# Attention of a two-layer mixer: a second PSUM bank for the outputs, one bank less for the late key scores

## What was changed

The outputs alternate between banks 4 and 5 by group, and a group waits for the one two before it instead of the one before it. The late keys give bank 5 up and have bank 2 alone; their scores wait for the exponentials of the tile before instead of the tile two before. The early keys keep banks 6 and 7.

```diff
         def key_bank(j, t):
-            return 6 + t % 2 if j < EARLY else (2, 5)[t % 2]
+            return 6 + t % 2 if j < EARLY else 2
...
                     n = j * T + t
                     if t == 0:
                         pe.wait_ge(k_loaded[j % 2], i * 32 + (j // 2 + 1) * 16)
-                    if n >= 2:
-                        pe.wait_ge(k_exp, i * NT + (n - 1))
+                    if j < EARLY:
+                        if n >= 2:
+                            pe.wait_ge(k_exp, i * NT + (n - 1))
+                    else:
+                        pe.wait_ge(k_exp, i * NT + n)
                     scores(k_stack[j % 2], t, key_bank(j, t)).then_inc(ks_summed, 1)
...
-                            if t % OUT_TILES == 0 and group >= 1:
-                                pe.wait_ge(o_ready, i * NOG + group)
+                            if t % OUT_TILES == 0 and group >= 2:
+                                pe.wait_ge(o_ready, i * NOG + (group - 1))
                             pe.wait_ge(qpT_ready, i * NT + (b * T + t + 1))
                             for h in range(2):
                                 at = (t % OUT_TILES * 2 + h) * VW
                                 for a in range(2):
-                                    last = nc.tensor.matmul(m.ps[0:P, 4, at:at + VW],
+                                    last = nc.tensor.matmul(m.ps[0:P, 4 + group % 2, at:at + VW],
...
-                                ov = m.ps[0:P, 4, 0:n * 2 * VW].rearrange("p (t h c) -> p t h c", h=2, c=VW)
+                                ov = m.ps[0:P, 4 + group % 2, 0:n * 2 * VW].rearrange("p (t h c) -> p t h c", h=2, c=VW)
```

## The computation

```python
def softmax_kernel(data, proj, is_query, eps=0.0001):
    data_dash = einsum('bhnd,md->bhnm', data * normalizer, proj)
    diag = sum(data ** 2, axis=-1, keepdims=True) * 0.5 * normalizer ** 2
    m = max over the features (query), or over nodes and features (key)
    return ratio * (exp(data_dash - diag - m) + eps)
for i in range(2):
    y = layernorm(x, ln1_g[i], ln1_b[i])
    q, k, v = y @ Wq[i] + bq[i], y @ Wk[i] + bk[i], y @ Wv[i] + bv[i]   # 8 heads
    qp, kp = softmax_kernel(q, proj[i], True), softmax_kernel(k, proj[i], False)
    d_inv = 1.0 / einsum('bhnm,bhm->bhn', qp, kp.sum(axis=2))
    ctx = einsum('bhnm,bhnd->bhmd', kp, v)
    o = einsum('bhmd,bhnm,bhn->bhnd', ctx, qp, d_inv)
    x = x + o @ Wo[i] + bo[i]
    y = layernorm(x, ln2_g[i], ln2_b[i])
    x = x + gelu(y @ W1[i] + b1[i]) @ W2[i] + b2[i]
```

## Where the time went without the edit

| | |
|---|---|
| median of 3 runs | 2227.69 us |
| lowest, highest | 2220.57, 2233.27 us |
| the profiled execution's own time | 2227.69 us |
| its span | 2225.9 us |
| TensorE busy | 1960.4 us (88%) |
| TensorE weight loads | 1607.9 us (72%) |
| VectorE busy | 891.4 us (40%) |
| ScalarE busy | 607.0 us (27%) |
| mean granted clock of TensorE | 0.931 |

### Profiler output for the unedited kernel

One profiled execution on the slowest core, in us unless ns is written; L12 is line 12 of the kernel. 1 busy time (PEld: TensorE's weight loads), 2 busy tenths in 40 slices (PEclk: granted clock), 3 DMA queues, 4 the chain that ended last, 5 costly groups with the idle time before them and its releaser, 6 DMA issues. The chain is left out here.

```text
span 2225.9 us, 28867 instructions
## 1 busy us (share of the span) xinstructions
PE 1960.4 (88%) x9764; PEld 1607.9 (72%) x9765; DVE 891.4 (40%) x1745; ACT 607.0 (27%) x1113; POOL 592.4 (27%) x408
## 2 busy tenths in 40 slices
PE   0767998999999989998989989999799898899992
PEld 0444656888888867776979977788688798778881
DVE  8777612111111134444134446422532353462237
ACT  5722102111111111104234552112142364331110
POOL 3000213232323123206312003433262300063332
PEclk9999898999999999998787899999888798999996
DMA  2010402121311285226621100111164111001111
GB/s 52 1 48 0 153 0 81 72 104 71 104 71 66 94 284 165 95 86 164 169 73 40 46 20 1 39 38 39 55 166 131 47 43 62 1 29 48 39 47 46
DMA packets 75221, 160.62 MB, mean 72 GB/s; under 512 B 9616, under 2 KB 24500, under 8 KB 73306
## 3 DMA queue, kind: packets, MB, share of 16 engines
q1 hardware_dynamic: 75092, 158.92, 22.3%
HBM read 103.30 MB, written 55.59 MB: 71 GB/s over the span
## 5 line engine op out<-in xcount | busy, mean ns | idle before, releaser
L561 PE MATMUL ps<-yT,wslot 128*128 128x500 f32 (+1 forms) x576 | 210.3, 365 | 13.4 <-POOL wslot L1706 4.8
L563 PE MATMUL ps<-yT,wslot 128*128 128x500 f32 (+1 forms) x576 | 206.8, 359 | 0.0
L562 PE MATMUL ps<-yT,wslot 128*128 128x500 f32 (+1 forms) x576 | 206.8, 359 | 0.0
L787 PE MATMUL ps<-g,adj 125*125 125x512 f32 x800 | 191.3, 402 | 16.9 <-issue 16.9
L787 PEld LDWEIGHTS ps<-g,adj 125*125 125x125 f32 x800 | 151.4, 190 | 56.8 <-issue 18.2
L1706 POOL TENSOR_TENSOR wslot<-mix_landing,wslot 128x2048 fp32r<-128x2048 f32 x24 | 110.9, 4622 | 213.3 <-ACT wslot L1389 213.3
L1710 POOL TENSOR_TENSOR hidT<-qpT,hidT 128x500 fp32r<-128x500 f32 (+1 forms) x96 | 104.4, 1090 | 197.9 <-DVE hidT L1544 197.9
L358 PE MATMUL ps<-key_hot,row_hot 125*125 125x500 bf16 x430 | 106.4, 388 | 46.0 <-DVE key_hot L328 35.8
L561 PE MATMUL ps<-parts,w 128*128 128x500 f32 (+1 forms) x384 | 136.4, 355 | 6.2 <-DVE bl L904 6.2
L1440 ACT ACTIVATE qpT<-ps,layer_cols 128x500 f32<-128x500 f32 (+1 forms) x96 | 58.2, 609 | 287.7 <-PE ps L563 243.0
L562 PE MATMUL ps<-parts,w 128*128 128x500 f32 (+1 forms) x384 | 136.3, 355 | 0.0
(11 more groups left out here) (262 smaller groups left out, 3822.4 us busy)
## 6 DMA issues: line engine op xcount, KB each, us to landing
mix_landing<-in_L_mix_W SPq DMA_DIRECT2D x16, 1024.0 KB, 5.1
qk_dram<-qk_parts SPq DMA_DIRECT2D x128, 125.0 KB, 2.4
g_dram<-staged SPq DMA_DIRECT2D x40, 256.0 KB, 2.0
u_dram<-staged SPq DMA_DIRECT2D x40, 256.0 KB, 2.0
g_in<-g_dram SPq DMA_DIRECT2D x40, 256.0 KB, 3.6
u_in<-u_dram SPq DMA_DIRECT2D x40, 256.0 KB, 2.7
k_stack<-qk_dram SPq DMA_DIRECT2D x8, 1250.0 KB, 6.2
q_stack<-qk_dram SPq DMA_DIRECT2D x8, 1250.0 KB, 8.2
```

The costliest lines, as they stand in the source:

```text
L561: nc.tensor.matmul(out, lhs_high, rhs_high, start=first, stop=False)
L562: nc.tensor.matmul(out, lhs_high, rhs_low, start=False, stop=False)
L563: return nc.tensor.matmul(out, lhs_low, rhs_high, start=False, stop=last)
L787: last = nc.tensor.matmul(m.ps[0:P, t % 2, :], counts if exact else counts.bitcast(F32), part if exact else part.bitcast(F32), start=(s == ...
```

## A guess before measuring

The prediction took TensorE to bound the attention part, so waits added or removed there change the time directly. Its terms, +22 - 7.5 = +14.5 us, gave 2242 us, with a range of 2231 to 2252 us.

## Timing with the edit

Slower: a run takes 0.7% more time than it did.

The change makes the kernel slower: the median goes from 2227.69 to 2243.09 us (19 runs each), a ratio of 1.007 with a 95% interval of 1.0055 to 1.0086. The profiled execution took 2245.74 us, with a span of 2243.9 us, 18.0 us longer than before.

A forecast was written before the change was run, and what follows sets the result against it.

The forecast's parts named there:

- two terms: Attention blocks: +22 us for late key scores waiting on one bank, -7.5 us for output waits removed by two banks.
- The gain from the second output bank: All eight attention blocks: one 1.0 us wait each for the previous output group goes, 8.0 us, counted as 7.5 us.
- The cost per wait: Blocks 0 and 1: late key scores wait for the previous tile's exponentials, starting about 1.3 us later, read after step 6.
- The later steps of a block: Blocks 0 and 1 of each layer: steps 5, 7 and 9 pay 1.3 us each, 3.9 us per block.
- The start of a block: Blocks 0 and 1 of each layer: steps 1 to 3 cost an estimated 2.7 us, older query exponential waits falling into it.
- The 4 us taken off for stretches at the 1.2 GHz level: Late-key blocks: in slow-clock stretches scores come late enough by themselves, so 26 us of added waits becomes 22 us.
- TensorE's busy time: Attention part: the forecast sum counted waits added and taken off, with no term for a change in busy time.
- The key term: Blocks 0 and 1 of both layers: one bank for late keys adds 6.6 us per block, 26 us, cut to 22 us.
- the output term: All eight attention blocks: the second output bank takes off 7.5 us of the 8.0 us of waits.
- The clock: Late-key blocks: idle time lifts the granted clock from 0.86 to 0.96, giving back a tenth of 160 us, near 2226 us.

## Afterwards

### Why the prediction was right, and where its parts were off

The prediction was 2242 us, from 2231 to 2252, slower at 65%; the kernel took 2243.09 us, against 2227.69 before. Its two terms and their signs were right. That the total came within 1.1 us is in part luck, as its smaller terms were off in opposite directions.

**The main cause.** An attention block has 12 steps, and in blocks 0 and 1 of each layer each of the first ten, steps 0 to 9, also makes the key scores of one tile ("late" keys). TensorE bounds these blocks and works in order. With one bank in place of two for the late key scores, the scores of a tile must wait until ScalarE's exponentials of the tile before have read the bank, and that wait stands ahead of transposes and output products that are ready. The trace shows TensorE's waits for key exponentials rising from 14.5 to 41.6 us. That it is this half of the change was shown by making it alone: the kernel with one bank for the late keys and the outputs as before took 2256.63 us against 2228.69 us, a ratio of 1.0116 (1.0097 to 1.0136). That most of the cost lies in the place of the wait was shown by moving the key scores behind the output products, with the whole change otherwise kept: 2226.36 us, ratio 0.9986 (0.9967 to 1.0004), with 16.1 us of those waits (the same move with two banks for the keys was not run).

**The gain from the second output bank, taken as 7.5 us: right within the noise.** The prediction read eight waits of 1.0 us for VectorE to read an output group, and expected the time to fall by nearly all of that. The eight waits went. With the fourth output group of each block in a bank of its own, and the keys' banks untouched, the kernel took 2219.23 us against 2228.69 us, a ratio of 0.9952 (0.9932 to 0.9972); 7.5 us would be 0.9966, inside the interval. The part that was feared to come back, in the next block's wait for query exponentials, was 2.4 us.

**The cost per wait, 1.3 us: right.** It was read from when the exponentials of step 6 ended and when the scores of step 7 started. After the change the same pair starts 1.28 us further apart.

**The later steps of a block: right.** The prediction had a wait at steps 5, 7 and 9, 15.6 us in the four blocks. The trace has exactly these, twelve in all, 14.5 us.

**The start of a block: too large.** The prediction took 2.7 us a block, 10.8 us in four, for steps 1 to 3, already less the older waits for query exponentials. The trace has two new waits a block, at steps 1 and 2, 12.7 us in all, and some 3 us of that is one delay in layer two, behind a VectorE operation of 4.53 us. Against them stand 8.2 us of waits for query exponentials that blocks 0 and 1 had before and have no more. That leaves 4.5 us.

**The 4 us taken off for stretches at the 1.2 GHz level: right in kind, and not that large where it can be seen.** In block 1 of layer one the scores of step 3 came in such a stretch, and the exponentials were done by then. The kernel with one bank for the keys and the outputs as before ran the same steps at full clock and waited 1.10 and 0.23 us at steps 2 and 3, where the changed kernel waited 0.73 and 0.00 us: the stretch saved 0.6 us in this block. The two misses cancel: 27.1 us of new waits less 8.2 us is 18.9 us in blocks 0 and 1, and with 2.0 us of query waits that came back in blocks 2 and 3 the net is 20.9 us, where 22 us were predicted.

**TensorE's busy time, put at nothing: too small.** The same stretches cost TensorE busy time. The changed kernel was busy 2.9 us longer than the one before. With the late keys' second bank alone removed it was 18.1 us longer in the profiled execution, the slowest of six, and the median was 28 us above before (26 us by the ratio). The key term by itself was thus short by some 4 to 6 us, and the output term by 2 to 3 us. One makes the kernel slower, the other faster, so they cancel in the total; neither miss is clear of the noise, as the intervals are 22 to 30 us and 6 to 15 us. What makes the clock fall in one block and not in another was not isolated.

**The clock, named as the strongest way to no loss: it did not go that way.** The prediction asked whether added idle time would lift the granted clock of these blocks from 0.86 to the 0.96 of block 2 and give about 16 us back. The 0.96 was read from a stretch that leaves out the start of block 2. The whole block had 0.87 before the change, and its first 7.3 us had 0.50 (a row has the stretch and its length, the busy us of TensorE, its weight loads, VectorE, ScalarE and GpSimd, then the granted clock, the DMA share and GB/s):

```profile
1257.70:1265.00 7.30, 5.78 (x26) 5.49 (x27) 3.08 (x12) 2.47 (x6) 0.00 (x0) 0.50 0.00 0
```

Blocks 0 and 1 of layer two were at 0.97 and 0.95 before, with nothing left to win. Over the profiled execution the clock was 0.928 after the change where it had been 0.931. In block 1 of layer one the kernel with two banks for both (keys and last output group) ran at a granted clock of 1.00 throughout; the changed kernel had a stretch at the lower level after its first wait, and took 42.30 us in place of 34.60, of which 3.3 us are busy time that the other didn't need. The first row is the kernel with two banks for both, the others are the changed kernel:

```profile
1219.80:1254.40 34.60, 32.49 (x283) 31.61 (x282) 21.60 (x46) 23.06 (x52) 4.58 (x1) 1.00 0.33 124
...
1223.30:1229.90 6.60, 4.21 (x28) 3.69 (x27) 4.80 (x14) 3.70 (x10) 0.00 (x0) 0.83 0.86 342
1229.90:1235.00 5.10, 4.94 (x25) 4.94 (x26) 2.76 (x5) 2.46 (x7) 0.00 (x0) 0.55 0.02 5
1235.00:1265.60 30.60, 26.66 (x232) 25.90 (x231) 13.15 (x29) 17.45 (x37) 4.55 (x1) 1.00 0.22 77
```

The row of 6.60 us holds waits of 1.83 and 0.73 us; between the two TensorE was already slow, as four products of query scores took 1.20 us, where they take 0.72 us at full clock. The row of 5.10 us, busy nearly all the time, is at mostly half clock (0.55). The Trainium skill, in "TensorE: Matmul & The Clock Gate", section "Part 1: The HAM clock gate", has it that the throttled state is the default and activity releases it, so idle time would lower the clock, not raise it. The medians of the clock fit that direction: 0.925 with the keys' bank alone removed (the most waiting), 0.928 for the whole change, 0.930 before, 0.931 to 0.932 with the outputs' bank alone. But the steps are small beside the 0.919 to 0.936 of one and the same kernel, and waiting isn't all of it: the kernel with the key scores moved waited less than the one before (40.4 against 43.6 us for exponentials and outputs) and had 0.929, and in the kernel before, ahead of block 0 of layer one, TensorE was busy for 23.43 of 24.80 us at 0.52:

```profile
1157.50:1182.30 24.80, 23.43 (x105) 21.91 (x106) 5.04 (x9) 1.90 (x5) 11.28 (x10) 0.52 0.12 46
```

That row goes against the rule taken by itself, as TensorE was busy for 94% of it at about half clock.

### What to carry to other kernels

A bank taken from one use and given to another is two terms of opposite sign, and each is read from its own wait: what ends the wait for the bank that is given (here VectorE's read, 1.0 us eight times), and how long the bank that is taken stays occupied, from first write to last read (here 3.46 us, through a ScalarE queue that does two other things first) against the time to its next use (2.24 us). Before a second buffer is paid for, look at when the waits occur: here all of them were at one place in each block, where another user's bank was already free, and sharing it in time gave 0.9952 with both of the keys' banks kept. And where a buffer must be single, put the instruction that waits for it behind work that is ready: the same products in another order brought the changed kernel from 1.007 to 0.9986 of the time before, though not to the 0.9952 of the kernel that keeps two.

Banks must be shared with care, whichever columns are used: the Trainium skill, in "PSUM — Partial Sum Buffer", section "PSUM bank collisions raise a hardware error", asks to guard PSUM with semaphores by bank and quadrant of partitions, or simply by bank, and not by address. No run here tries an unguarded access; the late keys and the outputs wait for their whole bank.

### What the runs showed of the hardware that was not expected

Most of the spread between executions of one program goes with the granted clock. Over all 52 executions on record the changed kernel ran from 2229.14 us at a mean granted clock of 0.936 to 2260.06 us at 0.919: 31 us for 0.017, or about 1.8 us for 0.001. The kernel with the keys' bank alone removed had 0.922 to 0.926 in all its six executions, where the kernel before had a median of 0.930. By an estimate from these figures some 8 us of its 28 us go with a lower clock (4 to 5 thousandths at 1.8 us). The waits of its profiled execution add 15.8 us (24.0 more for key exponentials, 8.7 less for query exponentials, 0.5 more for the sum of the values), and the rest is not accounted for. A change that adds waits in a part bound by TensorE can thus cost more than the waits that the trace lists; that waiting is the cause of the lower clock is what the order of most of these runs suggests, and was not tested by itself.

A short VectorE operation can take many times its usual length: 0.16 us became 4.53, 4.30 and 4.00 us in three of the five traces, each time at the start of a block 0, beside a group of GpSimd additions. The additions ended within 0.05 us of it each time; whether they caused it was not tested. In the changed kernel it made one wait of TensorE some 3 us longer, as much as two of the waits that the change adds. It stands in other places from one trace to the next, so a sum of waits from one trace has an error of that size.
